# Unused bf16 products among the one-column modulation products, and an earlier second folding of the value weights

### Which function is being tuned?

```python
mod = (_silu(L0_c) @ L0_wmod).reshape(L0_c.shape[0], 6, 1, -1)     # sa, ca, ga, sb, cb, gb
h = _layernorm(x) * (1 + ca) + sa
x = x + ga * attention(h)        # 16 heads: latent down/up projections, rope on half, causal softmax
h = _layernorm(x) * (1 + cb) + sb
x = x + gb * small_ffn(h)
# second layer: the same frame with its own mod,
# a selective state-space scan (512 channels, 16 states) and a butterfly ffn (gelu)
...
v_lat = (x @ Wv_down).reshape(b, t, H, L)
v = jnp.einsum('bthl,ld->bhtd', v_lat, Wv_up)
```

### What was edited?

A helper is added that issues bf16 products of the identity with itself, 512 columns, into PSUM bank 4, and whose result nothing reads. One such product follows each of the 12 modulation outputs but the last. The second folding of the value weights moves from behind step 0 of "attend" to right behind the modulation products, and four more unused products follow it.

```diff
+            def keep_busy(bank, times):
+
+                for _ in range(times):
+                    mm(PS[:, bank, :].rearrange("p (a n) -> p a n", a=4), identb[:, :],
+                       identb[:, :].unsqueeze(1).broadcast_to([P, 4, P]), start=True, stop=True)
+
...
                 for n in range(2):
                     for k in range(CT):
                         last = modulation(mod_cols[:, b, n, k:k + 1], l, kind + n, k)
+                        if (b, n, k) != (len(MOD_ROWS) - 1, 1, CT - 1):
+                            keep_busy(4, 1)
             last.then_inc(ev("mod_psum"), 1)
+            fold_of_values(1)
+            keep_busy(4, 4)
...
                         times_v(g - LAG, part_of)
                     if maxima and MAX_PER_STEP * j + 2 + part_of < MAXES:
                         scores_for_max(hg * MAXES + MAX_PER_STEP * j + 2 + part_of)
-                if st == 0:
-                    fold_of_values(1)
             advance(parts, DONE - 1)
```

### What did one profiled run look like?

One profiled execution on the slowest core, in us unless ns is written; L12 is line 12 of the kernel. 1 busy time (PEld: TensorE's weight loads), 2 busy tenths in 40 slices (PEclk: granted clock), 3 DMA queues, 4 the chain that ended last, 5 costly groups with the idle time before them and its releaser, 6 DMA issues. The chain is left out here.

```text
span 586.9 us, 9766 instructions; the slowest of 8 cores (581.7 to 586.9 us)
## 1 busy us (share of the span) xinstructions
PE 511.6 (87%) x3814; PEld 328.9 (56%) x3814; DVE 401.1 (68%) x655; ACT 317.9 (54%) x465; POOL 299.7 (51%) x245
## 2 busy tenths in 40 slices
PE   2999898999999999998998598888888578788997
PEld 2955765555555776665443255454456344447846
DVE  3346577989899312447737879999998888894101
ACT  1313113443435768664557668889876677865230
POOL 1000150999999102012024388999997989931200
PEclk9999689999999999999999779999999999999999
DMA  8964574400000000000010212122211211000011
GB/s 212 255 220 128 178 214 167 150 4 2 3 2 2 4 2 2 2 2 0 3 37 0 56 37 54 49 43 55 54 36 37 37 36 37 19 0 1 0 37 36
DMA packets 22195, 32.47 MB, mean 55 GB/s; under 512 B 4515, under 2 KB 13219, under 8 KB 22147
## 3 DMA queue, kind: packets, MB, share of 16 engines
q1 hardware_dynamic: 20918, 30.73, 19.5%
q10 hardware_dynamic: 1232, 1.12, 0.6%
HBM read 24.25 MB, written 1.21 MB: 43 GB/s over the span
## 5 line engine op out<-in xcount | busy, mean ns | idle before, releaser
L833 POOL TENSOR_TENSOR arena<-arena 128x1024 f32<-128x1024 f32 x44 | 103.5, 2365 | 15.5 <-DVE arena L1430 14.5
L1019 ACT ACTIVATE arena<-PS 128x1024 f32<-128x1024 f32 x72 | 73.6, 1024 | 68.8 <-PE PS L1738 52.1
L2100 PEld LDWEIGHTS PS<-ident,arena 128*128 128x128 f32 x512 | 59.6, 144 | 82.7 <-issue 34.5
L2100 PE MATMUL PS<-ident,arena 128*128 128x128 f32 x512 | 75.0, 283 | 34.8 <-ACT z_first L1038 19.5
L1302 DVE TENSOR_REDUCE slots<-PS 128x1 f32<-128x512 f32 (+3 forms) x152 | 93.0, 659 | 17.4 <-PE PS L1728 15.5
L1085 ACT ACTIVATE PS<-arena,a_neg 128x512 f32<-128x512 f32 x128 | 87.7, 688 | 12.3 <-DVE arena L1530 10.9
L1530 DVE TENSOR_TENSOR_SCAN arena<-PS,carry,arena 128x512 f32<-128x512 f32 x64 | 79.0, 1270 | 11.6 <-ACT PS L1085 11.6
L1530 DVE TENSOR_TENSOR_SCAN arena<-PS,arena 128x512 f32<-128x512 f32 x64 | 74.0, 1208 | 4.3 <-ACT PS L1085 4.2
L1725 PE MATMUL PS<-arena 96*128 96x512 bf16 (+3 forms) x192 | 58.4, 341 | 6.0 <-DVE slots L1302 2.2
L1738 PE MATMUL PS<-arena 99*128 99x128 bf16 x576 | 55.4, 219 | 0.0
L833 POOL TENSOR_TENSOR arena<-arena,cos 128x1024 f32<-128x1024 f32 x20 | 47.4, 2368 | 10.8 <-DVE arena L1530 10.8
(11 more groups left out here) (245 smaller groups left out, 919.8 us busy)
## 6 DMA issues: line engine op xcount, KB each, us to landing
arena<-b_d SPq DMA_DIRECT2D x22, 256.0 KB, 3.7
arena<-arena SPq DMA_DIRECT2D x22, 192.0 KB
cos<-b_d SPq DMA_DIRECT2D x10, 256.0 KB, 3.7
arena<-arena SPq DMA_DIRECT2D x22, 64.0 KB
z_first<-in_x SPq DMA_DIRECT2D x2, 512.0 KB, 8.0
arena<-in_WqT SPq DMA_DIRECT2D x1, 1024.0 KB, 11.7
arena<-in_WkT SPq DMA_DIRECT2D x1, 1024.0 KB, 14.2
w_in<-in_WvT SPq DMA_DIRECT2D x1, 1024.0 KB, 17.2
```

The lines of the kernel that those rows point to most:

```text
L833: u_ready.step(pool.tensor_tensor(u_r[u % UPAIRS], dtx[:, 2 * p:2 * p + 2, half_cols(h)], bb[q % BRING].unsqueeze(1).broadcast_to([P, 2, H ...
L1019: ins = A(pT[g % P_RING], PS[:, 2 * (g % 2):2 * (g % 2) + 2, :].rearrange("p a n -> p (a n)"), ACT.Exp, scale=SCALE)
L2100: last = tr(PS[:, TURN_BANKS[j % 2], d * P:(d + 1) * P], h_r[q % HROUNDS][:, d, j * P:(j + 1) * P], ident[:, :])
```

### What were the times without the change?

| | before |
|---|---|
| median of 3 runs | 591.44 us (590.86 to 593.82) |
| profiled execution: time, span of its slowest core | 588.93 us, 586.9 us |
| busy PE, DVE, ACT, POOL | 87%, 68%, 54%, 51% |
| later modulation products on PE (line 1565) | 58.93 to 64.34 us |
| first load that waits for them (`low_w`) issued | 66.67 us |
| DMA share 94 to 96, 96 to 98, 98 to 100 us | 1.03, 0.47, 0.12 |
| maxima of the first head group sent, first product that needs them | 98.03, 102.47 us |

### What was predicted before the run?

TensorE, at half clock where "attend" opens, was taken to set the pace. Full clock would end the maxima about 4 us earlier; about one lost at the loads, some 3 pass on: 588.3 us, range 586.2 to 591.5.

### Faster or slower?

New time over old: 1.0055, so slower.

| | before | after |
|---|---|---|
| median of 15 runs each | 592.98 us | 597.14 us |
| ratio after / before | | 1.0055 (95%: 1.0032 to 1.0078) |
| profiled execution: time, span of the slowest core | 588.93, 586.9 us | 595.15, 593.2 us |
| spans of the eight cores | 581.7 to 586.9 us | 578.5 to 593.2 us |

The change makes the kernel about half a per cent slower.

The account below looks back on a forecast made before the run.

Parts of the forecast that it names:

- TensorE sets the pace at the opening of attention, and VectorE waits for it: Where "attend" opens: TensorE at half clock leaves VectorE idle 5.80 and 1.15 us for scores before its last 30 maxima.
- The clock stays at full speed: From about 64 us, where it fell to half before: step 0's scores take 1.25 us instead of 2.5.
- 11 products before the end of the modulation cost 2.4 us: Unused 512-column products at about 0.22 us each; the modulation ends near 66.6 us instead of 64.3.
- The maxima end 4 us earlier: VectorE starts near 69.9 us, runs 38 maxima at 0.58 us almost without a gap, and ends near 92.2.
- About one microsecond is lost where the maxima meet the loads, and some 3 pass on: Maxima sent at 94 us instead of 98 meet loads filling the DMA until 98; some 3 us of gain remain.
- The reason given for it: Some 3 us pass on because TensorE, VectorE and GpSimd are all over nine tenths busy afterwards and only follow.
- The way to the other side: Clock still falls near 66 us, added products push step 1 about 1.4 us later: 592.8 us; slower by over 0.5%: 0.07.
- The time before: Starting time of the forecast's sum for the kernel before: 591.44 us, the median of three executions.

### Why was the prediction wrong?

**The main cause.** The change makes TensorE and VectorE reach the end of the first head group 2 to 4 us earlier on six of eight cores, and the small transfer of the negated maxima, which must follow, now comes 1.1 to 7.7 us behind a load of 1 MB instead of 7.0 to 9.8. On the slowest core it was sent 1.1 us behind that load instead of 7.5 us (3.5 us of this are the lead, 2.8 us a load that went out later), needed 6.3 us to land instead of 2.2, and TensorE stood idle for 4.6 us. Its granted clock then went to half (1.2 GHz) from 97.6 to 111.3 us, just where the dense score products of attention begin. Three of eight cores fell behind such a wait of 2.4 to 4.6 us and a fourth without one; these four needed 531.2 to 537.8 us from the first later modulation product to the end, the four that kept it 523.6 to 527.7, and the slowest of the eight sets the time. That wait and fall make the loss is shown by taking them away. Just ahead of the transfer TensorE is busy about 1.3 of 2 us, a thin stretch in which the clock can fall as well. With the maxima sent ahead of three loads and seven unused products in the thin stretch, the clock stayed up on all eight cores there, the part behind the first product that needs the maxima took 482.3 to 484.5 us (484.0 to 484.4 before the change), and the kernel ran at 0.9894 of the kernel before (0.9843 to 0.9945) instead of 1.0055. The same two cures without the change gave 0.9945 (0.9914 to 0.9976): with them in place the change no longer loses.

**Each step of the prediction.**

- *TensorE sets the pace at the opening of attention, and VectorE waits for it.* Right. On core 7 after the change the 38 maxima run in 21.74 us without a gap; about 22 were forecast.
- *The clock stays at full speed.* Wrong. It still falls at 59 to 66 us on every core, but for 3.4 to 10.2 us instead of 13.7 (17 on one core). On core 7 the folding took 2.37 us, between the 1.94 at full clock and the 3.56 before.
- *11 products before the end of the modulation cost 2.4 us.* Too high: the modulation took 6.8 us on core 7 where 5.4 had been read on another core, 1.4 us more for 11 products (and 64.3 and 2.4 make 66.7 us for its end, not 66.6). The one-column products around them close up: the second pair of an output starts 0.14 us behind the first instead of 0.22.
- *The maxima end 4 us earlier.* Too much for most cores: they end 33.2 to 36.7 us after the first later modulation product, against 36.7 to 37.3 on seven cores before. Core by core that is 2.0 to 3.8 us on seven cores (on one of them against the 40.2 us of the core that had been at half clock for 17) and 0.3 on one.
- *About one microsecond is lost where the maxima meet the loads, and some 3 pass on.* This is the step that failed. The collision was seen and priced as a short delay of a transfer, and the distance to the loads was taken from where they had been, though the last one went out later on three of the four cores that fell (by 2.1 to 4.2 us). On core 7 the first product that needs the maxima came 44.6 us after the first modulation product instead of 43.3, so the lead was already turned into a loss of 1.3; and from there to the end the core needed 493.2 us instead of 484.4. The second, larger term, 8.8 us, comes mostly with the clock, which no term of the sum held for this place; a wait of 2.9 us for VectorE and a half-clock stretch of 3.4 us at 166 us are in it too. That a lead passes on where the clock stays up was right: with both cures the first product that needs the maxima came 39.4 to 42.8 us after the first modulation product, 40.5 in the mean, against 43.0 to 43.5 on seven cores before, and the part behind it stayed as long as before. The reason given for it was a little too strong: from 100 to 112 us on core 1 before, TensorE, VectorE and GpSimd were busy 89, 90 and 86% of the time, not all over nine tenths.
- *The way to the other side: the added products do not hold the clock, run at half speed and push the next step later, 592.8 us.* Its first half came true, its price did not: the clock fell, but the half-clock stretch was shorter on all cores, and the loss came 30 us later.
- *The time before.* The sum started from 591.44 us, the median of three executions; that of fifteen is 592.98. The ratio of 1.0055 doesn't depend on it.

The Trainium skill's page "TensorE: Matmul & The Clock Gate", section "HAM oscillation — how this bites in real kernels", describes that a wait of TensorE for a transfer lets its clock be lowered, so that the products behind it start slow. The trace agrees: core 7 stood idle 4.6 us and had 0.50 behind it, and of the changed kernel with only the thin stretch filled just the three cores that waited 1.9 us or more fell. The Trainium skill's page "DMA: Bandwidth & Descriptors", section "Queues, rings and completion order", says that on each of the DMA engines descriptors are consumed in ring order; the trace agrees in that 8 KB, sent 1.1 us behind 1 MB from the same engine, took 6.3 us instead of 2.2.

**A second cause beside the wait.** With only the maxima sent ahead of the loads, no core waited for them, and yet 4 of 8 fell for 3.4 to 6.8 us; the ratio was 1.0017 (0.9981 to 1.0053). The fall followed the thin stretch, where TensorE is busy about 1.3 of 2 us. It is no work of the change: seven of those eight cores had no lead (their maxima ended 38.6 to 38.8 us after the first modulation product), and in the kernel before with only the loads moved one core fell there too, for 3.4 us. With this stretch filled alone the ratio was 1.0075 (1.0035 to 1.0114), since the waits were left. How much each cure is worth by itself is less clear than that both together help. In another measurement with only the maxima sent first, four of six cores at full clock needed 524.0 to 524.8 us from the first modulation product to the end, about as with both cures (521.7 to 527.3), and the two others, which fell for 6.8 us, 527.7 and 531.6; other cores, whose clock was lowered from outside, set its time.

**What stays open.** The thin stretch looks the same before and after. Core 4 in the kernel before:

```profile
92.00:94.00 2.00, 1.51 (x9) 1.15 (x9) 1.45 (x6) 0.22 (x1) 0.00 (x0) 1.00 0.58 198
94.00:96.00 2.00, 1.31 (x9) 1.15 (x9) 0.00 (x0) 0.60 (x1) 0.00 (x0) 1.00 0.38 153
```

and in the kernel after:

```profile
90.00:92.00 2.00, 1.60 (x9) 1.15 (x9) 1.28 (x6) 0.10 (x2) 0.00 (x0) 1.00 1.06 360
92.00:94.00 2.00, 1.39 (x4) 1.27 (x5) 0.00 (x0) 0.55 (x1) 0.00 (x0) 0.63 0.63 225
```

The work is alike and the clock falls in one and not in the other. Why it held on all eight cores of the one profile of the kernel before was not settled; other executions of it seem to lose it at times, since in twelve of them 41 of 96 cores had a mean granted clock of 0.971 or less and seven of the eight profiled cores 0.973 or 0.974. So the profile before, of an execution of 588.93 us where the median is 592.98, makes the kernel before look steadier than it is. The share of the change in the gain of 1% when both cures are in is not measured well either: the two cures without the change gave 0.9945 (0.9914 to 0.9976), and the two intervals touch. The cores speak for a share: up to the first product that needs the maxima, 43.0 to 43.2 us without the change and 39.4 to 42.8 with it, 40.5 in the mean.

### What carries over to other kernels?

When a change lets the engines reach a transfer earlier, read what stands in front of that transfer in its queue, and how far behind it the small transfer was sent before; put small transfers that the critical engine waits for ahead of loads that are needed later. Look where those loads go out after the change, not only where they went out before. Price a new wait of TensorE not by its length alone but with a half-clock stretch behind it (here 6.8 to 13.7 us with waits of 2.4 to 4.6 us), and look at every core, since with eight of them the one that falls sets the time. Unused products cost little when they stand in waits that exist anyway: seven of them filled two waits of 0.9 and 0.7 us, and on core 1, which never waited for the transfer, the first product that needs the maxima came 41.1 us after the first modulation product in both cases. Where the clock falls in some executions and not in others, one profile is not the kernel.

### What did the hardware show that was not expected?

- With the one-column modulation products followed one for one by a 512-column product the clock still fell at 59 to 66 us on all eight cores, but the half-clock stretch was shorter, 3.4 to 10.2 us instead of 13.7.
- Three transfers of 8 KB took 1.9 to 2.5 us where they were sent 5.1 us or more behind a load of 1 MB, and 3.5 to 6.3 us where it was 1.1 to 4.9 us (eight cores of the changed kernel). The distance is not all: with the thin stretch filled one core sent them 6.0 us behind it, and they took 3.8 us.
- A fall of 3.4 us in the thin stretch cost about 1.4 us, with only the maxima sent first: 46.4 against 45.0 us from the first modulation product to the first product that needs the maxima.
- With the thin stretch filled, waits of 1.9 us and more were followed by half clock (3 of 3 cores), and waits of 0.5 us or less were not (5 of 5). In the changed kernel a wait of 1.0 us was not, nor were waits of 0.7, 1.2 and 1.6 us with only the folding moved.
- The core with the wait of 4.6 us lost 14.2 us against the best one (537.8 against 523.6 us). Besides the half-clock stretch of 13.7 us it had a wait of 2.9 us for VectorE and a half-clock stretch of 3.4 us at 166 us, which were not looked into.
- 11 unused products between pairs of one-column products cost 0.13 us each (1.4 / 11), where such products in a row take 0.22 each.
